# Attention values of fourteen heads kept undivided until the feed-forward, with one copy per step in place of two transposes

### What is the reference?

```python
def xattn(query, key, value, key_padding_mask, relative_bias, ...):   # H = 16, DH = 16
    q = split_heads(query @ Wq.T + bq); k = split_heads(key @ Wk.T + bk); v = split_heads(value @ Wv.T + bv)
    scores = jnp.einsum('bhqd,bhkd->bhqk', q, k) / jnp.sqrt(DH) + relative_bias
    scores = jnp.where(key_padding_mask[:, None, None, :], scores, -jnp.inf)
    attn = jax.nn.softmax(scores, axis=-1)
    out = jnp.einsum('bhqk,bhkd->bhqd', attn, v).transpose(0, 2, 1, 3).reshape(query.shape)
    return out @ Wo.T + bo

def ffn(x, U1, V1, b1, U2, V2, b2):                                    # rank 64, width 1024
    return gelu((x @ U1) @ V1 + b1) @ U2 @ V2 + b2

x = x + jnp.tanh(g_xattn[0]) * xattn(layernorm(x), ctx_1024, ctx_1024, mask, ...)
x = x + jnp.tanh(g_ffn[0]) * ffn(layernorm(x), ...)
```

### What does the change do?

For the first 28 steps (heads 0 to 13) the PSUM bank is copied as it stands, sums and all, by one VectorE copy that stands between the two halves of the period's last `bias_scores`; it is stored undivided. The last two heads keep the old way. Near the end of the attention the sums of all 14 heads are read back from DRAM, for each half of the batches, as 112 rows of 256 numbers, inverted on VectorE (the first half in four pieces of 64 columns, the second in one) and stored in DRAM. In the feed-forward the inverted sums are loaded, each row repeated over 16 partitions, into a part of `k_st` that the attention has left, and GpSimd multiplies them into the loaded values (`scale_values`) before ScalarE splits these. TensorE's `weigh` waits for the copy in place of the transpose. The loads of the values move one batch earlier.

```diff
@@ -37,8 +37,12 @@
 ROWS_T = 3 * DH + 3
 STACK_LOADS = 16 * 8
 VALUE_LOADS = 16 * 2
-FIRST_LOADS = 16 * 4
+SCALE_LOADS = 16 * 2
 LAST_ROWS = 6 * DH
+
+RAW_HEADS = 14
+RAW = 2 * RAW_HEADS
+SUM_ROWS = RAW_HEADS * TT
 M_LOADS = 16 * 2
 TURN_LOADS = 16 * 4
 ORDER = ((0, 0), (2, 0), (0, 1), (2, 1), (1, 0), (3, 0), (1, 1), (3, 1))
@@ -67,7 +71,7 @@
 
 
 def flamingo_kernel(nc, x, ctx_t, mask, g_xattn, g_ffn, rel_bias, bias_t, Wq, bq, Wk, bk, Wv, bv, Wo, bo,
-                    U1, V1, b1, U2, V2, b2, out, qk_parts, m_rows, values):
+                    U1, V1, b1, U2, V2, b2, out, qk_parts, m_rows, values, scales):
 
     with ExitStack() as ctx:
         def sb(name, shape, dt=F32, stack=ctx):
@@ -149,7 +153,7 @@
         p_sb = sb("p_sb", [P, RING, 2, S])
         o_sb = sb("o_sb", [P, 2, S])
         o_turned = sb("o_turned", [P, S // VW, VW])
-        sb("behind_o", [P, S])
+        sums = sb("sums", [P, 2, S // 2])
 
         late = sb("late", [P, 7 * S])
         x1 = late[:, 0:6 * S].rearrange("p (b t d) -> p b t d", b=KEPT, t=TT)
@@ -160,6 +164,8 @@
         n_l = sb("n_l", [P, J, S], F32R)
         xn3 = sb("xn3", [P, TT, D])
         raw_t, parts_t = (raw_even, raw_odd), (parts_even, parts_odd)
+
+        scale_in = [k_st[:, SLOTS[u]].bitcast(F32) for u in range(2)]
 
         ident_zero = sem("ident_zero")
         ident_done = sem("ident_done")
@@ -228,7 +234,13 @@
         o_ready = sem("o_ready")
         o_stored = [sem(f"o_stored{u}") for u in range(2)]
 
+        sums_in = [sem(f"sums_in{half}") for half in range(2)]
+        sums_inverted = sem("sums_inverted")
+        scales_stored = [sem(f"scales_stored{half}") for half in range(2)]
+        scale_loaded = [sem(f"scale_loaded{u}") for u in range(2)]
         n_loaded = [sem(f"n_loaded{u}") for u in range(2)]
+        n_copied = [sem(f"n_copied{u}") for u in range(2)]
+        n_scaled = sem("n_scaled")
         x3_loaded = [sem(f"x3_loaded{u}") for u in range(2)]
         n_high = sem("n_high")
         n_low = sem("n_low")
@@ -264,6 +276,8 @@
         bias_tv = bias_t.rearrange("h (t p) q -> h p t q", p=P)
         parts_v = qk_parts.rearrange("z (j p) k s -> z p k j s", p=P)
         values_v = values.rearrange("o (j h) (g r) s -> o g j h r s", j=J, r=VW)
+        sums_v = values.rearrange("o h (g r) s -> o (h g) r s", r=VW)
+        scales_v = scales.rearrange("o (h g) s -> o g h s", g=TT)
 
         def column(v):
             return v.rearrange("(j p) -> p j", p=P)
@@ -389,6 +403,29 @@
                 half, g = place(b)
                 for j in range(J):
                     sp.dma_start(n_in[:, u, j, :], values_v[half, g, j, :, 0:DH]).then_inc(n_loaded[u], 16)
+                sp.wait_ge(scales_stored[half], 32)
+                sp.wait_ge(n_scaled, i - 1)
+                load_scales(i)
+
+            def load_scales(i):
+                half, g = place(POST[i])
+                for j, heads in ((0, slice(0, H // J)), (1, slice(H // J, RAW_HEADS))):
+                    n = heads.stop - heads.start
+                    src = scales_v[half, g, heads].rearrange("h (o s) -> h o s", o=1).broadcast_to([n, DH, S])
+                    sp.dma_start(scale_in[i % 2][0:DH * n, j], src).then_inc(scale_loaded[i % 2], 16)
+
+            def load_sums(half):
+                for u in range(2):
+                    sp.wait_ge(o_stored[u], STORED * (RAW_HEADS - 1 + half))
+                for c in range(2):
+                    sp.dma_start(sums[SUM_ROWS * c:SUM_ROWS * (c + 1), half],
+                                 sums_v[half, 0:SUM_ROWS, DH, c * S // 2:(c + 1) * S // 2]).then_inc(sums_in[half], 16)
+
+            def store_scales(half):
+                sp.wait_ge(sums_inverted, half + 1)
+                for c in range(2):
+                    sp.dma_start(scales[half, :, c * S // 2:(c + 1) * S // 2],
+                                 sums[SUM_ROWS * c:SUM_ROWS * (c + 1), half]).then_inc(scales_stored[half], 16)
 
 
             def load_first_values(u):
@@ -401,7 +438,7 @@
                 at = LAST_ROWS + DH * (e % 2)
                 for u in range(2):
                     g = place(POST[u])[1]
-                    sp.dma_start(n_in[at:at + DH, u, 1, :], o_sb[VW * g:VW * g + DH, e % 2, :]).then_inc(n_loaded[u], 16)
+                    sp.dma_start(n_in[at:at + DH, u, 1, :], o_sb[VW * g:VW * g + DH, e % 2, :]).then_inc(n_copied[u], 16)
 
             def load_tokens(i):
                 b, u = POST[i], i % 2
@@ -424,10 +461,20 @@
                     load_m(e + 1)
                 if 2 <= e < 2 + N_CONSTS:
                     load_const(e - 2)
+                if e == STEPS - 2:
+                    sp.wait_ge(scales_stored[0], 32)
+                    for u in range(2):
+                        sp.wait_ge(turned_done, 8 * (RAW + u + 1))
+                        load_scales(u)
                 if e in (STEPS - 3, STEPS - 2):
                     copy_first_values(e - 1)
                 if e >= 1:
                     store_values(e - 1)
+                if e == STEPS - 5:
+                    load_sums(0)
+                if e == STEPS - 3:
+                    store_scales(0)
+                    load_sums(1)
                 if e == STEPS - 4:
                     for u in range(2):
                         sp.wait_ge(o_stored[u], STORED * 13)
@@ -438,15 +485,18 @@
                 sp.wait_ge(o_stored[u], STORED * (STEPS // 2 - 1))
             load_values(2)
             load_tokens(2)
+            load_values(3)
             store_values(STEPS - 1)
+            store_scales(1)
 
             for i in range(B + 1):
                 if 1 <= i < B - 2:
-                    if i == 2:
+                    load_tokens(i + 2)
+                if 1 <= i < B - 3:
+                    if i == 1:
                         for u in range(2):
                             sp.wait_ge(o_stored[u], STORED * (STEPS // 2))
-                    load_values(i + 2)
-                    load_tokens(i + 2)
+                    load_values(i + 3)
                 if i:
                     for k in range(2):
                         sp.wait_ge(y_done, 2 * i - 1 + k)
@@ -502,7 +552,7 @@
                 nc.gpsimd.tensor_tensor(m_parts[:, u, :, 1, :].bitcast(F32R), src, m_parts[:, u, :, 0, :], ALU.subtract).then_inc(m_low, 1)
 
             def divide(e):
-                pool.wait_ge(recip_done, e + 1)
+                pool.wait_ge(recip_done, e + 1 - RAW)
                 nc.gpsimd.tensor_tensor(o_turned[:, :, 0:DH], o_turned[:, :, 0:DH],
                                         o_recip[:, :].rearrange("p (k o) -> p k o", o=1).broadcast_to([P, S // VW, DH]),
                                         ALU.mult).then_inc(o_scaled, 1)
@@ -547,6 +597,14 @@
                 row = row_b[:, 0:1, :].broadcast_to([P, TT, D])
                 nc.gpsimd.tensor_tensor(x3[:, u], x3[:, u], row, ALU.add).then_inc(x_biased, 1)
 
+            def scale_values(i):
+                u = i % 2
+                pool.wait_ge(n_loaded[u], VALUE_LOADS * (i // 2 + 1))
+                pool.wait_ge(scale_loaded[u], SCALE_LOADS * (i // 2 + 1))
+                for j, rows in ((0, P), (1, LAST_ROWS)):
+                    ins = nc.gpsimd.tensor_tensor(n_in[0:rows, u, j, :], n_in[0:rows, u, j, :], scale_in[u][0:rows, j], ALU.mult)
+                ins.then_inc(n_scaled, 1)
+
             split_m(0)
             for e in range(STEPS):
                 h = 2 * (e // 4) + e % 4 + 1
@@ -555,15 +613,18 @@
                     split_m(e + 1)
                 if more:
                     split_bias(h)
-                if e:
+                if e > RAW:
                     divide(e - 1)
                 if more:
                     split_rest(h)
                 if e == STEPS - 2:
+                    for i in range(2):
+                        scale_values(i)
                     pool.wait_ge(rows_done, 1)
                     for i in range(2):
                         bias_tokens(i)
             reciprocal_root(0, moments3, var_eps3, root3_done)
+            scale_values(2)
             divide(STEPS - 1)
 
             def bias_result(i):
@@ -577,6 +638,8 @@
                 if i and i + 1 < B:
                     bias_tokens(i + 1)
                 bias_result(i)
+                if i + 3 < B:
+                    scale_values(i + 3)
 
         @block.scalar
         def _(act):
@@ -754,14 +817,17 @@
                 copy(ps[:, T_BANK + 2:T_BANK + 4, :], src).then_inc(seeded, 1)
 
             def first_values():
-                act.wait_ge(n_loaded[0], FIRST_LOADS)
+                act.wait_ge(n_copied[0], 32)
+                act.wait_ge(n_scaled, 1)
                 for j in range(J):
                     ins = nc.scalar.activation(n_h[:, j, :], n_in[:, 0, j, :], ACT.Identity, bias=bv_col[:, j:j + 1])
                 ins.then_inc(n_high, 1)
 
             def split_values(i):
                 u = i % 2
-                act.wait_ge(n_loaded[u], FIRST_LOADS + VALUE_LOADS * (i // 2))
```

(68 more changed lines are left out.)

### What did one profiled run look like?

One profiled execution on the slowest core, in us unless ns is written; L12 is line 12 of the kernel. 1 busy time (PEld: TensorE's weight loads), 2 busy tenths in 40 slices (PEclk: granted clock), 3 DMA queues, 4 the chain that ended last, 5 costly groups with the idle time before them and its releaser, 6 DMA issues. The chain is left out here.

```text
span 677.5 us, 12615 instructions
## 1 busy us (share of the span) xinstructions
PE 619.3 (91%) x4188; PEld 284.4 (42%) x4188; DVE 518.5 (77%) x1454; ACT 509.5 (75%) x597; POOL 219.7 (32%) x292
## 2 busy tenths in 40 slices
PE   8869994999999999999999999999998789999997
PEld 7658871223232333323232333232232346566663
DVE  4736659779898899889899989899997755655642
ACT  4746751589998998999899999999898755555543
POOL 5542122045035026027116116225200324444420
PEclk9989996589999999999999999999999989999999
DMA  6658998677797787687787787777754231434001
GB/s 200 222 206 307 345 386 293 129 174 199 198 232 188 179 211 199 173 223 186 184 212 184 194 212 180 195 216 180 199 160 124 78 110 55 115 96 120 32 32 62
DMA packets 80561, 121.74 MB, mean 180 GB/s; under 512 B 21606, under 2 KB 35302, under 8 KB 80495
## 3 DMA queue, kind: packets, MB, share of 16 engines
q10 hardware_dynamic: 38336, 67.66, 37.4%
q1 hardware_dynamic: 42030, 53.24, 26.6%
q0 software_dynamic: 128, 0.03, 0.0%
HBM read 78.26 MB, written 29.88 MB: 160 GB/s over the span
## 5 line engine op out<-in xcount | busy, mean ns | idle before, releaser
L900 DVE CUSTOM_DVE_ANT_0 late<-ps,bias_q 128x512 f32<-128x512 f32 x512 | 329.3, 683 | 42.2 <-PE ps L1116 37.2
L745 ACT ACTIVATE p_sb<-ps 128x1024 f32<-128x1024 f32 x256 | 251.7, 1022 | 38.2 <-PE ps L1163 26.5
L1176 PE MATMUL ps<-p_sb,v_all 128*17 128x512 f32 x1024 | 137.5, 609 | 8.1 <-ACT p_sb L745 7.3
L1116 PE MATMUL ps<-k_st,q_st 49*128 49x512 f32 x512 | 130.0, 503 | 13.0 <-DVE mx L900 10.8
L584 ACT ACTIVATE ps<-seed_t 128x1024 f32<-128x1024 f32 x123 | 126.5, 1029 | 18.8 <-issue 13.1
L1163 PE MATMUL ps<-q_st,k_st 51*128 51x512 f32 x512 | 123.9, 479 | 14.2 <-ACT ps L584 5.6
L1116 PEld LDWEIGHTS ps<-k_st,q_st 49*128 49x128 f32 x512 | 50.5, 191 | 140.2 <-DVE mx L900 119.8
L1163 PEld LDWEIGHTS ps<-q_st,k_st 51*128 51x128 f32 x512 | 48.8, 187 | 88.3 <-issue 48.7
L1148 PE MATMUL ps<-turn,ident 96*32 96x512 bf16 x1024 | 80.8, 393 | 0.7 <-ACT p_sb L745 0.7
L506 POOL TENSOR_TENSOR o_turned<-o_turned,o_recip 128x256 f32<-128x256 f32 x32 | 19.9, 623 | 180.1 <-DVE o_recip L939 180.1
L812 ACT ACTIVATE hT<-ps,b_col 128x512 f32<-128x512 f32 x64 | 39.7, 690 | 18.1 <-PE ps L1232 18.1
(11 more groups left out here) (114 smaller groups left out, 861.8 us busy)
## 6 DMA issues: line engine op xcount, KB each, us to landing
bias_q<-xattn_relative_bias_dram ACTq DMA_DIRECT2D x60, 256.0 KB, 5.1
qk_parts_dram<-even_parts SPq DMA_DIRECT2D x8, 1024.0 KB, 7.0
k_st<-qk_parts_dram ACTq DMA_DIRECT2D x64, 128.0 KB, 3.0
seed_t<-in_bias_turned_dram ACTq DMA_DIRECT2D x32, 256.0 KB, 2.8
values_dram<-o_sb SPq DMA_DIRECT2D x32, 256.0 KB, 2.5
q_st<-qk_parts_dram SPq DMA_DIRECT2D x58, 128.0 KB, 4.0
turn<-late ACTq DMA_DIRECT2D x32, 192.0 KB, 3.6
turn<-parts_even ACTq DMA_DIRECT2D x28, 192.0 KB, 3.9
```

The source lines that it names most:

```text
L745: nc.scalar.activation(p_sb[:, n % RING], ps[:, bank:bank + 2, :], ACT.Exp).then_inc(exp_done, 1)
L900: nc.vector.tensor_tensor_reduce(out=t_sb[:, s, :], in0=ps[:, score_bank(j), :], in1=bias_q[:, h % 2, qt, :], scale=1.0, scalar=LOWEST, op ...
L1116: nc.tensor.matmul(ps[:, score_bank(2 * i + s), :], q_st[at:at + ROWS_S, u, pair, qt * P:(qt + 1) * P], k_st[at:at + ROWS_S, u, pair, :], ...
L1176: ins = nc.tensor.matmul(ps[VW * g:VW * g + VC, O_BANK, :], v_all[:, h, TT * b + kt, :], p_sb[:, ORDER.index((kt, pair)), s, :], start=(k ...
```

### How long did it take before?

| | |
|---|---|
| median of 3 runs | 677.5 us |
| the runs | 676.09, 677.5, 681.97 us |
| the profiled execution, its own time | 679.25 us |
| its span | 677.5 us |
| PE (TensorE) busy | 619.3 us, 91% |
| DVE (VectorE) busy | 518.5 us, 77% |
| ACT (ScalarE) busy | 509.5 us, 75% |
| POOL (GpSimd) busy | 219.7 us, 32% |
| mean of a tile of `bias_scores` (L900), of an exponential (L745), of a seed (L584) | 683, 1022, 1029 ns |
| granted TensorE clock, mean | 0.964 |

### Faster or slower?

The kernel now needs 1.4% more time.

The changed kernel takes 686.95 us (median; its runs lie between 685.23 and 689.82) against 677.16 us before: a ratio of 1.0142, with a 95% interval from 1.0097 to 1.0187. It is slower by 1.4%. Every ratio here leaves out the executions that fell in the chip's slower state, and the medians do not, so the two can differ a little. Its profiled execution spans 686.7 us, 9.2 more than the 677.5 of before.

A forecast was written before the change was run, and what follows sets the result against it. No attention engine is free: VectorE sets the pace where it turns values, and ScalarE becomes the limit after the change; TensorE sets the feed-forward. 677.5 - 12.5 (steps) + 1 (inversions, early GpSimd work) = 666 us, range 659.5 to 672.5.

The forecast's parts named there:

- shorter steps: 28 attention steps: less VectorE work and fewer ScalarE waits save 0.45 us a step, 12.5 us in all.
- 1 us put on at the end: End of the attention: inversions of 64 columns and GpSimd work ahead of the first values add 1 us.
- The work taken from VectorE: Attention steps: transposes and reciprocal of 0.91 and 0.63 us go, a 0.62 us copy comes; 0.92 us less a step.
- this way: Attention steps: the maxima's way through DRAM causes part of ScalarE's 18.8 us of waits; no size of its own.
- The feed-forward behind the hand-over: Feed-forward: GpSimd's two products add 2.4 us a batch, fit in 6.66 us idle; TensorE sets the stage, nothing added.
- The rival: Hand-over: late multiplication for first batches stalls ScalarE, steps gain only 5 us, 681 us; no chance of its own.

### Why was the prediction wrong?

The forecast was 666 us: 12.5 us taken off for shorter steps and 1 us put on at the end. The kernel took 686.95 us against 677.16, slower by 1.4%. Both terms failed: in the traces the steps gained 1.6 us, and the end, from the last time VectorE turns the row maxima, lost 10.7.

**The main cause** of the loss is the hand-over from the attention to the feed-forward. The change puts GpSimd's scaling, and the DMA loads that it needs, on the path of the first three batches. With that work left out for these three batches alone the kernel took 676.18 us: the hand-over costs 10.8 us. The forecast had put 1 us for it together with the inversions, from no row of the trace. Without this term the change would have been no measurable gain (ratio 0.9983, from 0.9942 to 1.0024); with it, it is a loss.

It has four links, read from the traces:
- The loads of the scales hold up the first values. SyncE issues four loads (896 KB with the sixteenfold repetition) from 523.60 us, and GpSimd gets the first pair at 531.25. The small copies of the last head's values, issued behind them at 526.52, land 8.19 us later; with the loads of the first two batches left out they land after 1.9 us. ScalarE stands for 5.00 us.
- VectorE's first low part stands still beside GpSimd: the two of a batch take 6.86 us in place of 1.41. With only GpSimd's order changed, the token additions ahead of the scaling, they took 2.26 us and the kernel 681.24 us, 5.7 less.
- The third batch's scaling stands ahead of the last step's division in GpSimd's order. With the first two batches unscaled it waited 6.89 us for its scales, held up VectorE for 4.93 us, and the kernel still took 680.47 us. In the changed kernel as it was made, the division came 1.2 us after its operands and TensorE stood for 2.42 us.
- TensorE stood in these gaps, and the granted clock was 0.50 (1.2 GHz) from 534.1 to 547.8 us: the first projection's matmuls took 0.41 us and not 0.28. The kernel before had 3.4 us at that level in its hand-over.

**The work taken from VectorE was forecast rightly.** 0.92 us in a step were expected; 0.91 and 0.63 us went and a copy of 0.61 us came, 0.93 in all.

**The gain from it was mis-sized.** The forecast turned it into 0.45 us a step, 12.5 us, on the argument that ScalarE's waits for TensorE and for issue (18.8 us before) would mostly go. They are 19.1 us after, and 12.7 to 17.2 in four other traces with the same steps. The middle step fell by 0.28 us, from 13.03 to 12.75, which over 28 steps is 7.8 us; but two steps of 14.97 and 16.72 us, with TensorE at half clock in part of them, are 6.2 us over the middle one, and the steps together gained 1.6 us. In the four other traces they gained 1.0 to 7.0 us, so none of the five comes near 12.5. The kernel with the three batches unscaled says the same without a trace: no measurable gain.

**Where the gain went** is shown in part. The row maxima go through DRAM and back in each step, and the time that matmuls stood for them rose from 3.6 to 8.4 us (6.4 to 10.0 in the five traces). The forecast named this way as something that takes part of the gain, but not as something that grows. That a shorter step leaves less time to hide it is the likely reason; it was argued and not tested. With the three batches unscaled and SyncE's loads of the query stacks put ahead of the maxima's store, the kernel took 668.20 us instead of 676.18, 9 us under the kernel before, which takes 4 us longer with the same edit. So the order of SyncE's work around the maxima limited the changed kernel and not the one before. The edited traces still had a pause of 2.13 us for the maxima and a stretch at half clock, and they show only 4.5 of the 8.0 us.

**What the runs do not settle** is what starts each fall of the clock. The changed kernel and its variants show one or two in the steps, at different places, and the kernel before with SyncE's edit alone shows two, with 681.21 us, though its matmuls then waited only 0.3 us for the maxima. In seven of these nine falls ScalarE's issue of one bias load, 0.60 us as a rule, took 1.27 to 2.09 us and began 3.9 to 5.4 us ahead of the fall; ahead of the other two TensorE stood 1.76 and 2.13 us for the maxima. The kernel before has neither: in its one trace no such issue takes more than 1.11 us and no matmul in the steps waits a whole microsecond. But the other traces also have slow issues, up to 1.61 us, and a pause of 2.54 us, with no fall behind them. What makes an issue slow, and why the kernel before had none, was not tried.

**The feed-forward behind the hand-over was right.** The two products of a batch took 2.52 us against 2.4 estimated and fitted into GpSimd's idle time. With five batches scaled, the stretch from the last turn of the maxima to the end took 158.1 us, against 159.3 before.

**The rival was right in kind and too weak in size.** It had the multiplication late for the first batches and the steps' gain at 5 us, 681 us in all. That is within 1% of 677.5, an outcome that got a chance of 14%; slower by over 1%, as it came, got 4%. The steps' gain of 5 us lies inside what the five traces show. What it missed is which link is late. The store, the load back and the inversion of the first half were over when SyncE, behind its load of the last maxima at 522.13 us, came to the sixteenfold loads; these alone took 7.65 us to the first product, where plain loads and stores of 128 to 256 KB in the kernel before land after 2.5 to 5.1 us in the median. And it had nothing for VectorE standing beside GpSimd, nor for the division behind the third scaling.

On the stall of VectorE, the Trainium skill's page "SBUF — State Buffer", section "Who interferes with whom", says that a VectorE instruction with two SBUF inputs contends with a GpSimd instruction that reads SBUF, and that the one that comes second is blocked for the whole of the other. The trace agrees: the low part reads two tiles in SBUF, and its slowest instance took 6194 ns where the median is 743. It was held over one product and two additions of GpSimd in a row. The view of that line (minimum, median, maximum in ns):

```profile
L1066 DVE SCALAR_TENSOR_TENSOR n_l<-n_in,bv_col,n_h x16: 720/743/6194, 536.1 to 647.1; 128x512 fp32r<-128x512 f32 x16
```

On the late scales, the Trainium skill's page "DMA: Bandwidth & Descriptors", section "Rules for kernel authors", says that a transfer whose outermost dimension has fewer than 16 entries stays on at most that many DMA engines. The scale loads have 8 and 6 heads outermost. No run here tried another order of the dimensions, so whether this is why they land late stays open.

### What carries over to other kernels?

Work that is moved off a busy stage is free only where its new place has slack for the first item too: the first batches behind a stage boundary have no stage before them to hide the loads and the products in. Find which load of such a chain can start last and price it, and what is queued behind it, by itself; and look in the in-order engine's program for what now stands ahead of work that others wait for. A gain per step is bounded by the next wait that does not shrink with the step. In a kernel that TensorE fills, a pause can be followed by a stretch at half clock that costs more than the pause did: pauses of 1.2 and 1.6 us here, and a step 4 us longer. And where the same steps differ by 6 us from trace to trace, a gain of 2 us in one trace is not a finding.

### What did the runs show of the hardware?

- A VectorE instruction with two SBUF inputs beside back-to-back GpSimd instructions took 6.19 us in place of 0.74: it started within one product, did not get its turn in front of the two additions that followed, and ended 0.55 us after the last of them. It need not be so: with the products left out and only the two additions beside it, the first low part took 1.53 us and ended 0.55 us after the first addition, and the second addition took 2.79 us in place of 2.35.
- The granted clock fell from 1.00 to 0.50 inside a stage in which TensorE was busy for over 90% of the time on the whole. Nine such stretches in the steps of seven traces lasted 3.4 to 13.7 us, and where one lay within a single step the step was 2 to 6.5 us longer.
- ScalarE's issue of one and the same bias load took 0.60 us as a rule and up to 2.09 us now and then, with its exponentials behind it.
- Copies of 32 KB from SBUF to SBUF landed 1.9 us after their issue began, and 6.3 to 8.2 us after it in three traces in which four sixteenfold loads had been issued ahead of them on the same queue.
